# Post-norm layer with routed experts on one core: the first token group's normalisation is split over two engines and its root moved ahead of a weight piece

## The chip, the cores and the metric

The kernel runs on one NeuronCore of a Trainium2 chip. Five engines work on their own instruction streams, each in order, and meet at semaphores: TensorE (PE), VectorE (DVE), ScalarE (ACT), GpSimd (POOL) and SyncE (SP), which here issues the loads and stores. Times are device microseconds of one execution. The kernel before took 388.74 us (median of 3 runs, 385.66 to 391.03); the execution that was profiled took 384.4 us, of which 382.7 us are the span of the trace.

## The reference

```python
# x: (2, 2048, 256) float32
qkv = einsum(x, w_qkv);  q, k, v = thirds of qkv
agent = q @ w_conv1                                     # one number per token
agent_attn = softmax_c((agent * scale) @ k)             # one row per batch
agent_v = softmax_n(v @ agent_attn) @ v                 # one row per batch
agent_tok = softmax(agent[:, :, None], axis=-1)         # over an axis of length 1
x = layernorm(x + agent_tok * agent_v[:, None, :])      # first norm
scores = softmax(x @ gate_w.T);  top 2 of 8 experts per token
z = sum over the two experts of score * (W2_e @ (y * silu(g)))   # y, g = halves of W1_e @ x
z = z + shared gated MLP (Ws1: 768 x 256, Ws2: 256 x 384)
out = layernorm(x + z)                                  # second norm
```

## The kernel before, in words

The 4096 tokens lie as 32 tiles of 128 rows (`xs`), 16 tiles per batch element; four tiles make a **group**, so there are eight groups. The kernel has three parts. The first computes the attention rows: dot products on VectorE (`dots`), weighted sums and small products on TensorE. The second goes group by group through the first norm, the gate, the shared MLP and the routing: per group, ScalarE computes squares (`statistics`), GpSimd the rough inverse root (`rough_rstd`), VectorE one Newton step (`inverse_std`, which counts `s_rs` up by two), ScalarE the normalised rows `x2` (`normalise`), TensorE eight 128 x 128 transposes into banks 0 and 1 (`transposes`), ScalarE the high half `xthi` (`rows_hi`), VectorE the low half `xtlo` (`rows_lo`), TensorE the gate logits (`logits_of`) and the products of the shared MLP (`first_layer`, `second_layer`). GpSimd then scatters the group's rows to the experts' regions in HBM. The third part runs 36 pairs of expert blocks and the second norm.

All float32 operands of the products are held as a high and a low half. The weights arrive in ten **pieces**: SP loads piece n into one of three ring buffers, ScalarE writes its high half (`high(n)`, which waits for the load and counts `s_whi`), GpSimd its low half (`low(n)`, which waits for `s_whi` and counts `s_wlo`). `room_for(n)` lets SP load piece n only when `s_wlo` has reached n - 2, that is when `low(n - 3)` is done, since both use the same buffer. Pieces 2 to 5 are 128 x 1536 numbers, 6 to 9 are 128 x 1024; pieces 8 and 9 (`w2rhi`, `w2rlo`) come in two transfers each.

No scheduler orders anything: each engine's order is the order of the calls in its block. Around the change these orders are, on ScalarE, `statistics(0)`, `channel_exp(1)`, `high(6)`, `high(7)`, `normalise(0)`, `rows_hi(0)`, `high(8)`, `statistics(1)`, `high(9)`, the load of the Silu table, then the groups, of which the first instruction is `silu(0, 0)`; on GpSimd `low(3)`, `low(4)`, `low(5)`, `rough_rstd(0)`, `token_softmax(1)`, `low(6)`, `low(7)`, `low(8)`, `rough_rstd(1)`, `low(9)`; on VectorE `channel_sum(1)`, `inverse_std(0)`, `token_reciprocal(1)`, `channel_spread(1)`, two additions of the attention row, a copy, four dots of batch element 1 (`token_logits(1, range(0, 4))`), `rows_lo(0)`, and then `group(0)`: `route`, `product(0, 0)`, `inverse_std(1)`, more dots, `hidden_lo(0, 0)`, `product(0, 1)` and so on. `channel_spread(1)` writes `wide[1]`, which the last small product of TensorE ahead of the transposes reads (L715).

Of the kernel before, what the change touches and what calls it, by code (L numbers as in the profile page):

```python
# [23 lines left out]
ALU = mybir.AluOpType  # L24
ACT = mybir.ActivationFunctionType
# [4 lines left out]
P = 128  # L30
B, N, C = 2, 2048, 256
TB = N // P
NT = B * TB
KC = C // P
# [4 lines left out]
G = 4  # L39
# [25 lines left out]
def post_norm_layer(nc, x, w_qkv, w_kv_t, w_conv, gate_t, w1_t, w2_t, ws1_t, ws2_t, out):  # L65
# [3 lines left out]
    with ExitStack() as ctx:  # L69
# [3 lines left out]
        def sem(name):  # L73
            return ctx.enter_context(nc.semaphore(name))
# [5 lines left out]
        xs = sb("xs", [P, NT, C])  # L80
# [128 lines left out]
        s_add, s_nm, s_sq = sem("att_added"), sem("ln1_mean"), sem("ln1_squares")  # L209
        s_row0, s_row1 = sem("value_row0"), sem("value_row1")  # L210

        s_x2, s_xtp, s_xhi, s_xt = sem("x2"), sem("x2t_psum"), sem("x2t_hi"), sem("x2t")
        s_rs, s_vareps = sem("ln1_rstd"), sem("ln1_var_eps")
        s_lg, s_m = sem("logits"), sem("chosen")
# [168 lines left out]
        def _(pool):  # L383
# [28 lines left out]
            def low(n):  # L412

                pool.wait_ge(s_whi, n + 1)
                pool.tensor_tensor(LO[n], RAW[n], HI[n].bitcast(F32), ALU.subtract).then_inc(s_wlo, 1)  # L415
# [6 lines left out]
            def token_softmax(b):  # L422

                pool.wait_ge(s_trc, b + 1)
                pool.tensor_tensor(tok[:, b, :], tok[:, b, :], tok2[:, b, :], ALU.mult).then_inc(s_tok, 1)

            def rough_rstd(g):

                tiles = slice(g * G, (g + 1) * G)
                pool.wait_ge(s_sq, (g + 1) * G)  # L430
                pool.tensor_scalar(vareps[:, tiles], square[:, tiles], 1.0 / C, EPS, ALU.mult, ALU.add).then_inc(s_vareps, 1)
                pool.wait_ge(s_vareps, g + 1)
                pool.tensor_tensor(rough[:, tiles], vareps[:, tiles], half[:], ALU.pow).then_inc(s_newton[0], 1)
# [8 lines left out]
            token_shift(1)  # L442
            low(3)
            low(4)
            low(5)
            rough_rstd(0)
            pool.wait_ge(s_rs, 2)
            token_softmax(1)
            low(6)
            low(7)  # L450
            low(8)
# [62 lines left out]
        def _(act):  # L514
            def high(n):

                act.wait_ge(s_raw[n], 16 * DMAS[n])
                act.activation(HI[n], RAW[n], ACT.Copy).then_inc(s_whi, 1)
# [44 lines left out]
            statistics(0)  # L563
            channel_exp(1)
            high(6)
            high(7)

            def normalise(g):

                act.wait_ge(s_rs, 2 * g + 2)  # L570
                if g >= 2:
                    act.wait_ge(s_sc[g % 2], 16 * K * G * (g // 2))
                    act.wait_ge(s_zev[1], g - 1)
                for t in range(G):
                    tile = g * G + t
                    ins = act.activation(x2[g % 2][:, t, 0:C], xs[:, tile, :], ACT.Identity,
                                         bias=minus[:, tile:tile + 1], scale=rstd[:, tile:tile + 1])
                ins.then_inc(s_x2, 1)
# [16 lines left out]
                act.wait_ge(s_bxp, j + 1)  # L595
                act.activation(bxhi[j % 2], bank_x[j % 2], ACT.Copy).then_inc(s_bxhi, 1)  # L596

            normalise(0)
            rows_hi(0)
            high(8)  # L600
            statistics(1)
# [86 lines left out]
        def _(pe):  # L688
# [81 lines left out]
            pe.wait_ge(s_glo, 1)  # L770
            pe.wait_ge(s_wlo, 2)

            def transposes(g):
                pe.wait_ge(s_x2, g + 1)
                for k in range(KC):
                    for t in range(G):
                        mm = pe.transpose(banks[k][:, t * P:(t + 1) * P], x2[g % 2][:, t, k * P:(k + 1) * P], ident[:])
                    mm.then_inc(s_xtp, 1)
# [92 lines left out]
                                          xq[j // 2 % 2][:, (2 * j + b) % 4, k * P:(k + 1) * P], ident[:])  # L871
                mm.then_inc(s_bxp, 1)

            transposes(0)
            for g in range(NG):
                group(g)
            pe.wait_ge(s_wlo, PIECES)
# [47 lines left out]
        def _(vec):  # L925
# [37 lines left out]
            def channel_sum(b):  # L963
                vec.wait_ge(s_act[b], act_at("exp"))
                vec.reciprocal(small[:, b, 1:2], small[:, b, 1:2]).then_inc(s_dve[b], 1)
# [38 lines left out]
            def inverse_std(g):  # L1004

                tiles = slice(g * G, (g + 1) * G)
                vec.wait_ge(s_newton[0], g + 1)
                vec.tensor_tensor(rn[:, 1, :], rough[:, tiles], rough[:, tiles], ALU.mult).then_inc(s_newton[1], 1)
                vec.wait_ge(s_newton[1], g + 1)
                vec.tensor_tensor(rn[:, 1, :], vareps[:, tiles], rn[:, 1, :], ALU.mult).then_inc(s_newton[2], 1)  # L1010
                vec.wait_ge(s_newton[2], g + 1)
                vec.tensor_scalar(rn[:, 1, :], rn[:, 1, :], -0.5, 1.5, ALU.mult, ALU.add).then_inc(s_newton[3], 1)
                vec.wait_ge(s_newton[3], g + 1)
                vec.tensor_tensor(rstd[:, tiles], rough[:, tiles], rn[:, 1, :], ALU.mult).then_inc(s_rs, 1)
                vec.wait_ge(s_rs, 2 * g + 1)
                vec.tensor_tensor(minus[:, tiles], nmean[:, tiles], rstd[:, tiles], ALU.mult).then_inc(s_rs, 1)
# [37 lines left out]
            channel_max(1)  # L1054
            layer_norm(1, range(0, 2))
            channel_sum(1)
            inverse_std(0)
            token_reciprocal(1)
            channel_spread(1)
            layer_norm(1, range(2, G))  # L1060
            vec.tensor_copy(row0[:], banks[6][:, 0:C]).then_inc(s_row0, 1)
            token_logits(1, range(0, 4))

            def rows_lo(g):

# [212 lines left out]
                    add_routed_input(g, u)  # L1278

            rows_lo(0)  # L1280
            for g in range(NG):
                group(g)

# [141 lines left out]
```

## Time and profile before

| what | value |
|---|---|
| median of 3 runs | 388.74 us (385.66 to 391.03) |
| profiled execution | 384.4 us, span 382.7 us |
| busy PE, PEld | 308.8 us (81%), 277.3 us (72%) |
| busy DVE, ACT, POOL | 259.7 us (68%), 195.5 us (51%), 198.7 us (52%) |
| chain that ended last, by engine | PE 53%, POOL 14%, DVE 13%, DMA 10%, issue 5%, ACT 3% |
| mean granted TensorE clock | 0.917 of full |

The share of an engine is taken over stages with different limits: the third part keeps TensorE nearly full, while in the stretch from about 38 to 72 us, where the change lies, TensorE waits, and the order of small steps on four engines decides. That stretch is read from the chain of waits and from the engines' timelines. In a timeline a row is start, duration, engine, line, operation, and in brackets how long the engine sat idle before it and which engine ended that.

### The profile page before, as it was taken

The page shows a single profiled execution, that of the slowest core. Times are in us where ns is not written, and L with a number is a line of the kernel's source. Part 1 is how long each engine was busy: PE and PEld are TensorE (multiplying, and loading weights), DVE is VectorE, ACT ScalarE, POOL GpSimd, SP SyncE. Part 2 cuts the span into 40 slices and gives each one's busy share as a digit, 9 for nine tenths or more (in the row PEclk, how much of TensorE's full clock was granted, in tenths as well). Part 3 has the DMA queues.
Part 4 walks back from the last instruction along what each step waited for, and adds up shares of the span by engine and source line. Part 5 has one row for each costly group of instructions (what it writes and reads, how often), then busy time and mean ns, then how long its engine had stood idle before and what let it go on. Part 6 is the DMA issues. An engine that isn't in the chain of part 4 may idle for free.

```text
span 382.7 us, 7454 instructions
## 1 busy us (share of the span) xinstructions
PE 308.8 (81%) x2080; PEld 277.3 (72%) x2080; DVE 259.7 (68%) x1032; ACT 195.5 (51%) x428; POOL 198.7 (52%) x213
## 2 busy tenths in 40 slices
PE   3657589789999989999999999999999999940000
PEld 2324377659898877988989999999999999930000
DVE  2884548756768697765898677766677777966044
ACT  1045765744547364462345665665655556576205
POOL 3069870727374663754714545544544576885200
PEclk9967759999999999999999999999999999995555
DMA  7967460212021215312544443344444599997994
GB/s 228 380 215 234 113 170 2 81 33 87 30 100 45 85 71 145 110 50 85 175 111 133 152 139 116 126 131 137 134 143 123 129 235 253 201 211 227 238 194 164
DMA packets 30486, 54.88 MB, mean 143 GB/s; under 512 B 4848, under 2 KB 21616, under 8 KB 30448
## 3 DMA queue, kind: packets, MB, share of 16 engines
q0 software_dynamic: 8832, 26.55, 24.7%
q1 hardware_dynamic: 21616, 27.86, 24.5%
q8 instruction: 19, 0.31, 0.4%
q14 instruction: 19, 0.16, 0.1%
HBM read 29.87 MB, written 24.53 MB: 142 GB/s over the span
## 4 chain that ended last, share of the span: by engine, by line
PE 53%; POOL 14%; DVE 13%; DMA 10%; issue 5%; ACT 3%; SPq 2%; ACTq 0%; POOLq 0%
PE bank L896 16%; PE bank L802 12%; PE bank L918 9%; DMA xs<-rows_out 5%; POOL rows_in L459 4%; PE bank L820 4%; PE bank L905 3%; PE bank L870 3%; DMA stage<-ws_t 3%; POOL rows_out L494 3%; POOL w1lo L415 3%; PE bank L787 3%; DVE mix L1213 1%; DVE xs L1001 1%; DVE htlo L1218 1%
## 5 line engine op out<-in xcount | busy, mean ns | idle before, releaser
L494 POOL DMA_INDIRECT rows_out<-stage,place x72 | 69.9, 971 | 71.0 <-ACT stage L656 57.9
L459 POOL DMA_INDIRECT rows_in<-x,slot x64 | 66.3, 1036 | 62.4 <-DVE slot L1111 45.4
L896 PE MATMUL bank<-w1hi,xthi 128*128 x144 | 39.8, 358 | 1.1 <-DVE xtlo L1229 1.1
L642 ACT ACTIVATE stage<-bank 128x384 f32<-128x384 f32 x36 | 17.7, 491 | 44.9 <-PE bank L896 44.9
L656 ACT ACTIVATE stage<-bank,weight 128x256 f32<-128x256 f32 x72 | 30.2, 471 | 17.6 <-PE bank L918 17.6
L588 ACT ACTIVATE mix<-bank 128x512 f32<-128x512 f32 x24 | 14.3, 595 | 46.2 <-PE bank L802 46.2
L896 PE MATMUL bank<-w1lo,xthi 128*128 x144 | 36.7, 336 | 0.0
L896 PE MATMUL bank<-w1hi,xtlo 128*128 x144 | 36.7, 335 | 0.0
L1229 DVE TENSOR_TENSOR xtlo<-bank,xthi 128x512 fp32r<-128x512 f32 x36 | 24.8, 688 | 14.8 <-ACT xthi L596 14.3
L802 PE MATMUL bank<-xthi,ws1hi 128*128 128x512 f32 x96 | 32.0, 416 | 2.0 <-DVE xs L1224 2.0
L1325 DVE TENSOR_TENSOR stage<-bank,stage 128x384 f32<-128x384 f32 x36 | 20.0, 556 | 16.7 <-ACT stage L642 16.7
L802 PE MATMUL bank<-xtlo,ws1hi 128*128 128x512 f32 x96 | 30.3, 397 | 0.0
L802 PE MATMUL bank<-xthi,ws1lo 128*128 128x512 f32 x96 | 30.3, 397 | 0.0
L820 PE MATMUL bank<-ws2hi,hthi 128*128 128x256 f32 x96 | 27.8, 290 | 1.8 <-DVE htlo L1218 1.8
L1213 DVE TENSOR_TENSOR mix<-bank,mix 128x512 f32<-128x512 f32 x24 | 16.5, 689 | 17.4 <-ACT mix L588 17.4
L820 PE MATMUL bank<-ws2lo,hthi 128*128 128x256 f32 x96 | 26.7, 279 | 0.0
L820 PE MATMUL bank<-ws2hi,htlo 128*128 128x256 f32 x96 | 26.7, 278 | 0.0
L941 DVE CUSTOM_DVE_ANT_0 junk<-xs,bank 128x256 f32<-128x256 f32 x64 | 22.9, 416 | 5.2 <-DMA xs<-x 3.0
L896 PEld LDWEIGHTS bank<-w1hi,xtlo 128*128 128x128 f32 x144 | 26.1, 188 | 0.0
L896 PEld LDWEIGHTS bank<-w1lo,xthi 128*128 128x128 f32 x144 | 26.0, 188 | 0.0
L896 PEld LDWEIGHTS bank<-w1hi,xthi 128*128 128x128 f32 x144 | 24.0, 189 | 2.0 <-issue 1.8
L918 PE MATMUL bank<-w2hi,hthi 128*128 x72 | 23.2, 322 | 1.1 <-ACT stage L656 1.1
(221 smaller groups left out, 874.1 us busy)
## 6 DMA issues: line engine op xcount, KB each, us to landing
stage<-rows_in SPq DMA_DIRECT2D x72, 133.0 KB, 2.2
xs<-rows_out POOLq DMA_DIRECT2D x16, 512.0 KB, 7.3
xs<-x SPq DMA_DIRECT2D x8, 512.0 KB, 8.3
out<-xs SPq DMA_DIRECT2D x7, 512.0 KB, 5.6
stage<-w_t SPq DMA_DIRECT2D x8, 384.0 KB, 3.9
rows_in<-clear SPq DMA_DIRECT2D x16, 133.0 KB
rows_out<-stage,place POOLq DMA_INDIRECT x72, 2.4
stage<-w_t SPq DMA_DIRECT2D x2, 512.0 KB, 3.9
```

Of the source, the lines that this page charges most:

```text
L459: pool.indirect_dma_start(rows_in[0:E * CAP, :], bass.IndirectOffsetOnAxis(slot[:, q * G + t, k:k + 1], 0), x2[q % 2][:, t, :], None).then ...
L494: pool.indirect_dma_start(rows_out[:, :], bass.IndirectOffsetOnAxis(place[:, 2 * j + b:2 * j + b + 1], 0), by[j % 4][:, b * C:(b + 1) * C] ...
L642: act.activation(bsg[j % 2], bank_h[j % 2][:, :, H:F], ACT.Silu).then_inc(s_bsg, 1)
L656: ins = act.activation(by[j % 4][:, b * C:(b + 1) * C], bank_y[:, b * C:(b + 1) * C], ACT.Copy, scale=weight[:, j // 2 % 2, at_w:at_w + 1])
L802: mm = pe.matmul(bank[:], w[:, k, o:o + P], xt[:, k, :], start=(a == 0), stop=(a == len(steps) - 1))
L820: mm = pe.matmul(bank[:, (t % 2) * C:(t % 2 + 1) * C], ht[:, m, t * P:(t + 1) * P], w[:, m, :], start=(t % 2 == 0 and m == 0 and a == 0), ...
L896: mm = pe.matmul(bank_h[j % 2][:, b, 0:F], bx[j % 2][:, (2 * b + k) * P:(2 * b + k + 1) * P], w[:, bass.ds(e, 1), k, :], start=(a == 0), s ...
L918: mm = pe.matmul(bank_y[:, b * C:(b + 1) * C], ht, w[:, bass.ds(e, 1), :], start=(a == 0), stop=(a == len(steps) - 1))
L941: vec.tensor_tensor_reduce(junk[:, nth % 2, :], xs[:, tile, :], row, 1.0, 0.0, ALU.mult, ALU.add, dst[:, b, t:t + 1]).then_inc(s_dot, 1)
L1213: vec.tensor_tensor(prod[buf(g, m)], banks[4 + 2 * buf(g, m)][:], sg[buf(g, m)], ALU.mult).then_inc(s_pr, 1)
L1229: vec.tensor_tensor(bxlo[j % 2], bank_x[j % 2], bxhi[j % 2].bitcast(F32), ALU.subtract).then_inc(s_bx, 1)
L1325: vec.tensor_tensor(bprod[j % 2][:, :, 0:H], bank_h[j % 2][:, :, 0:H], bsg[j % 2], ALU.mult).then_inc(s_bpr, 1)
```

## The change

Five things change, all of them in the first group.

- GpSimd: `rough_rstd(0)` and `token_softmax(1)` come ahead of `low(5)`. The wait ahead of `token_softmax(1)` is now for both VectorE tiles of the new normalisation instead of for `s_rs`.
- ScalarE normalises tiles 0 and 1 of group 0 only, each with its own count, and does so ahead of `high(7)` instead of behind it.
- VectorE normalises tiles 2 and 3 itself (`tensor_scalar`, behind `inverse_std(0)`); `channel_spread(1)` comes ahead of `inverse_std(0)`.
- TensorE transposes group 0 tile by tile (`first_transposes`), each tile behind its own count, instead of one half of the channels after the other behind one count. The later groups' count `s_x2` starts one lower, as group 0 no longer raises it.
- VectorE's four dots `token_logits(1, range(0, 4))` come behind `rows_lo(0)` instead of ahead of it.

```diff
@@ gpsimd @@
             low(3)
             low(4)
+            rough_rstd(0)
+            pool.wait_ge(s_first[1], 2)
+            token_softmax(1)
             low(5)
-            rough_rstd(0)
-            pool.wait_ge(s_rs, 2)
-            token_softmax(1)
             low(6)
@@ scalar @@
             high(6)
-            high(7)
...
-            normalise(0)
+            act.wait_ge(s_rs, 2)
+            for t in range(2):
+                act.activation(x2[0][:, t, 0:C], xs[:, t, :], ACT.Identity, bias=minus[:, t:t + 1],
+                               scale=rstd[:, t:t + 1]).then_inc(s_first[0], 1)
+            high(7)
             rows_hi(0)
             high(8)
@@ tensor @@
+            def first_transposes():
+                for t in range(G):
+                    pe.wait_ge(s_first[t // 2], t % 2 + 1)
+                    for k in range(KC):
+                        mm = pe.transpose(banks[k][:, t * P:(t + 1) * P], x2[0][:, t, k * P:(k + 1) * P], ident[:])
+                        if t == G - 1:
+                            mm.then_inc(s_xtp, 1)
+
             def transposes(g):
-                pe.wait_ge(s_x2, g + 1)
+                pe.wait_ge(s_x2, g)
...
-            transposes(0)
+            first_transposes()
@@ vector @@
             channel_sum(1)
+            channel_spread(1)
             inverse_std(0)
+            vec.wait_ge(s_rs, 2)
+            for t in range(2, G):
+                vec.tensor_scalar(x2[0][:, t, 0:C], xs[:, t, :], rstd[:, t:t + 1], minus[:, t:t + 1], ALU.mult,
+                                  ALU.add).then_inc(s_first[1], 1)
             token_reciprocal(1)
-            channel_spread(1)
             layer_norm(1, range(2, G))
             vec.tensor_copy(row0[:], banks[6][:, 0:C]).then_inc(s_row0, 1)
-            token_logits(1, range(0, 4))
...
             rows_lo(0)
+            token_logits(1, range(0, 4))
             for g in range(NG):
                 group(g)
```

GpSimd before, from the second `token_shift` to the last low half (`w1lo`, `w2lo`, `w2rlo` are the outputs of `low`, `vareps` and `rough` of `rough_rstd`, `tok` of the token softmax):

```order
L420 TENSOR_TENSOR tok<-stage 128x16
L415 TENSOR_TENSOR w1lo<-stage,w1hi 128x1536 x3
L431 TENSOR_SCALAR vareps<-square 128x4
L433 TENSOR_TENSOR rough<-vareps,half 128x4
L425 TENSOR_TENSOR tok<-tok 128x16
L415 TENSOR_TENSOR w2lo<-stage,w2hi 128x1024 x2
L415 TENSOR_TENSOR w2rlo<-stage,w2rhi 128x1024
L431 TENSOR_SCALAR vareps<-square 128x4
L433 TENSOR_TENSOR rough<-vareps,half 128x4
L415 TENSOR_TENSOR w2rlo<-stage,w2rhi 128x1024
```

and now:

```order
L421 TENSOR_TENSOR tok<-stage 128x16
L416 TENSOR_TENSOR w1lo<-stage,w1hi 128x1536 x2
L432 TENSOR_SCALAR vareps<-square 128x4
L434 TENSOR_TENSOR rough<-vareps,half 128x4
L426 TENSOR_TENSOR tok<-tok 128x16
L416 TENSOR_TENSOR w1lo<-stage,w1hi 128x1536
L416 TENSOR_TENSOR w2lo<-stage,w2hi 128x1024 x2
L416 TENSOR_TENSOR w2rlo<-stage,w2rhi 128x1024
L432 TENSOR_SCALAR vareps<-square 128x4
L434 TENSOR_TENSOR rough<-vareps,half 128x4
L416 TENSOR_TENSOR w2rlo<-stage,w2rhi 128x1024
```

The third of the three `w1lo` pieces, `low(5)`, now stands behind the root and the token softmax, and everything that follows it on this engine stands behind it as before.

ScalarE before, from the last weighted row of the attention to the first Silu (`w2hi`, `w2rhi` are outputs of `high`, `x_0` is the normalised group, `mix` the output of `silu(0, 0)`):

```order
L530 ACTIVATE att,small<-bank,small 128x256
L518 ACTIVATE w2hi<-stage 128x1024 x2
L576 ACTIVATE x_0<-xs,minus,rstd 128x256 x4
L584 ACTIVATE xthi<-bank 128x512 x2
L518 ACTIVATE w2rhi<-stage 128x1024
L543 ACTIVATE nmean<-rowsum 128x4
L548 ACTIVATE squares,square<-xs,nmean 128x256 x4
L518 ACTIVATE w2rhi<-stage 128x1024
L603 ACT_TABLE_LOAD
L588 ACTIVATE mix<-bank 128x512
```

and now:

```order
L531 ACTIVATE att,small<-bank,small 128x256
L519 ACTIVATE w2hi<-stage 128x1024
L600 ACTIVATE x_0<-xs,minus,rstd 128x256 x2
L519 ACTIVATE w2hi<-stage 128x1024
L584 ACTIVATE xthi<-bank 128x512 x2
L519 ACTIVATE w2rhi<-stage 128x1024
L544 ACTIVATE nmean<-rowsum 128x4
L549 ACTIVATE squares,square<-xs,nmean 128x256 x4
L519 ACTIVATE w2rhi<-stage 128x1024
L607 ACT_TABLE_LOAD
L588 ACTIVATE mix<-bank 128x512
```

Two of the four normalising instructions are gone and the other two stand between the two `w2hi` pieces; from `xthi` on, the order is the one of before.

VectorE before, from the reciprocal of the channel softmax to the low halves (the dots appear as pairs of `L941` rows, four pairs):

```order
L965 RECIPROCAL small<-small 128x1
L1008 TENSOR_TENSOR rn<-rough 128x4
L1010 TENSOR_TENSOR rn<-vareps,rn 128x4
L1012 TENSOR_SCALAR rn<-rn 128x4
L1014 TENSOR_TENSOR rstd<-rough,rn 128x4
L1016 TENSOR_TENSOR minus<-nmean,rstd 128x4
L997 RECIPROCAL tok<-tok 128x16
L970 TENSOR_SCALAR x_1<-bank,small 128x256
L1001 SCALAR_TENSOR_TENSOR xs,rowsum<-bank,tok,xs 128x256 x2
L1061 COPY row<-bank 128x256
L941 ISA junk,lv<-xs,bank 128x256
```

and now:

```order
L977 RECIPROCAL small<-small 128x1
L982 TENSOR_SCALAR x_1<-bank,small 128x256
L1020 TENSOR_TENSOR rn<-rough 128x4
L1022 TENSOR_TENSOR rn<-vareps,rn 128x4
L1024 TENSOR_SCALAR rn<-rn 128x4
L1026 TENSOR_TENSOR rstd<-rough,rn 128x4
L1028 TENSOR_TENSOR minus<-nmean,rstd 128x4
L1073 TENSOR_SCALAR x_0<-xs,rstd,minus 128x256 x2
L1009 RECIPROCAL tok<-tok 128x16
L1013 SCALAR_TENSOR_TENSOR xs,rowsum<-bank,tok,xs 128x256 x2
L1077 COPY row<-bank 128x256
L1083 TENSOR_TENSOR xtlo<-bank,xthi 128x512 x2
```

The spread of `x_1` (that is `wide[1]`) stands ahead of the Newton step, the two new normalising instructions behind it, and the low halves follow the copy directly, with the four dots behind them.

## Rows read from the trace of the kernel before

**Rows 1.** Chain of waits, 20 to 75 us: start us, us, engine, output, line.

```profile
31.36 10.40 POOL w1lo L415 x3
...
42.13 1.05 POOL rough L433
...
44.69 2.08 PE bank L715 x4
46.76 1.72 PE bank L777 x8
...
49.88 3.58 PE bank L787 x16
53.46 4.37 PE bank L802 x12
...
58.49 0.69 DVE mix L1213
...
69.80 1.20 DVE xtlo L1068 x2
```

**Rows 2.** Timeline of ACT, 38 to 60 us.

```profile
40.52 0.19 ACT L548 ACTIVATION_READ_ACCUMULATOR squares<-xs,nmean 128x1 f32 x1
...
44.20 2.08 ACT L576 ACTIVATE x<-xs,minus,rstd 128x256 f32<-128x256 f32 x4 [0.89 <-DVE minus L1016]
...
47.65 0.60 ACT L584 ACTIVATE xthi<-bank 128x512 fp32r<-128x512 f32 x1 [1.38 <-PE bank L777]
...
49.00 1.05 ACT L518 ACTIVATE w2rhi<-stage 128x1024 fp32r<-128x1024 f32 x1
...
52.15 1.04 ACT L518 ACTIVATE w2rhi<-stage 128x1024 fp32r<-128x1024 f32 x1
53.21 1.28 ACT L603 ACT_TABLE_LOAD   x1
57.85 0.60 ACT L588 ACTIVATE mix<-bank 128x512 f32<-128x512 f32 x1 [3.36 <-PE bank L802]
```

**Rows 3.** Timeline of PE, 41 to 42 us and 60 to 76 us.

```profile
41.21 0.71 PE L728 MATMUL bank<-ones,att 1*128 1x128 f32 x4 [1.33 <-ACT att L530]
...
67.84 0.38 PE L820 MATMUL bank<-ws2hi,hthi 128*128 128x256 f32 x1 [1.81 <-DVE htlo L1218]
```

**Rows 4.** Timeline of DVE, 44 to 60 us.

```profile
44.24 0.39 DVE L970 TENSOR_SCALAR x<-bank,small 128x256 f32<-128x256 f32 x1
...
49.14 0.69 DVE L1068 TENSOR_TENSOR xtlo<-bank,xthi 128x512 fp32r<-128x512 f32 x1 [0.16 <-ACT xthi L584]
...
54.87 0.16 DVE L1085 FIND_INDEX8 i<-x,logits 128x8 uint32<-128x8 f32 x1
54.95 1.33 DVE L1087 COPY x<-token 128x4 f32<-128x4 f32 x1
...
59.09 0.15 DVE L1008 TENSOR_TENSOR rn<-rough 128x4 f32<-128x4 f32 x1
```

**Rows 5.** Groups by line and shape, DVE: busy us, mean ns of one, idle before.

```profile
L1396 DVE TENSOR_SCALAR xs<-xs,ln2t 128x256 f32<-128x256 f32 x2 | 0.7, 409 | 0.0
```

**Rows 6.** Busy us (x instructions) of PE, PEld, DVE, ACT, POOL by window, PEclk, DMA share, GB/s.

```profile
43.00:56.00 13.00, 9.90 (x34) 8.42 (x35) 7.48 (x36) 8.92 (x19) 10.78 (x8) 0.50 0.68 166
59.20:73.00 13.80, 10.55 (x71) 8.65 (x71) 12.38 (x54) 8.34 (x15) 4.58 (x4) 1.00 0.09 31
```

**Rows 7.** Timeline of SP's queue, 41.5 to 42.2 us: issue of piece 8.

```profile
41.79 1.39 SPq L333 DMA_DIRECT2D stage<-w_t  x2
```

**Rows 8.** Timeline of POOL, 44 to 57 us.

```profile
44.65 4.72 POOL L415 TENSOR_TENSOR w2lo<-stage,w2hi 128x1024 fp32r<-128x1024 f32 x2
...
53.85 2.40 POOL L415 TENSOR_TENSOR w2rlo<-stage,w2rhi 128x1024 fp32r<-128x1024 f32 x1
```

**Rows 9.** View of line L333 (issues of pieces 8 and 9).

```profile
DMA to landing us min/median/max: 3.5/4.0/4.4
```

**Rows 10.** View of line L1087 (eight copies, one per group): duration ns min/median/max, first and last start.

```profile
L1087 DVE COPY x<-token x8: 149/154/1327, 55.0 to 176.0; 128x4 f32<-128x4 f32 x8
```

More of the change, by code:

```diff
@@ L210, in post_norm_layer @@
         s_row0, s_row1 = sem("value_row0"), sem("value_row1")
+        s_first = [sem(f"first_tiles_{n}") for n in ("scalar", "vector")]
         s_x2, s_xtp, s_xhi, s_xt = sem("x2"), sem("x2t_psum"), sem("x2t_hi"), sem("x2t")
```

## The prediction

> **What bounds the kernel now.** I read the page first: TensorE is busy 81% of the span, but in the slices of the page's second part it falls to 5 and 7 tenths between 38 and 77 us, where the change lies, so a mean says nothing here. The chain of waits for that stretch [rows 1] then gives the links in order: the weight piece `low(5)`, the last of three that end at 41.76; the root, up to 43.18; the last small product of the attention at 44.69; the eight transposes, up to 48.48; the gate logits from 49.88; the first twelve products of the shared MLP, up to 57.83; then, from `product(0, 0)` at 58.49 to the low halves of group 1 at 69.80, an unbroken run of VectorE. What counts at the end is therefore one moment: when `silu(0, 0)` on ScalarE hands its result to VectorE. It starts at 57.85. The third view, ScalarE's timeline [rows 2], shows what else leads to that moment: piece 8 at 49.00, the squares of group 1, piece 9 at 52.15, the table load, which ends at 54.49, and then 3.36 us of idleness that TensorE ends. So two paths meet at `silu(0, 0)`, and ScalarE's own has 3.36 us to spare. The reader is to see that a lead on TensorE's path is worth something only while those 3.36 us last.
>
> **TensorE's path.** `low(5)` leaves the place ahead of the root. Three pieces take 10.40 us, 3.47 each [rows 1], so `low(4)` ends at 38.29 and the root waits for the squares, which end at 40.71 [rows 2]. From the end of the piece to the end of the root it was 1.42 us (41.76 to 43.18); now 40.71 + 1.42 = 42.13, a lead of 1.05. The Newton step cannot use all of it: `channel_spread(1)` stands ahead of it now. It needs a TensorE product that ends at 41.92 [rows 3] and takes 0.39 [rows 4], so Newton starts at about 42.35 and ScalarE, 1.02 later as before (43.18 to 44.20), at 43.37, a lead of 0.83. One normalising instruction takes 2.08 / 4 = 0.52 us on ScalarE [rows 2], so tiles 0 and 1 are there at 43.89 and 44.41. VectorE's two cost 0.41 each: the row for the same operation at the same size is that of the last two output tiles [rows 5]; they end at 44.19. TensorE starts the small product at 42.39 instead of 44.69, since its operand is written earlier; at the 2.08 us of before it ends at 44.47, when all four tiles are there. "Tile by tile" is then worth next to nothing, and I price it at zero. Eight transposes at the 1.72 of before end at 46.19. Before, the first half of the channels was copied from 47.65 on [rows 2], 0.8 us ahead of the second; now the two come 0.2 apart, so the two copies to `xthi` queue, which costs about 0.3: the logits start at 46.19 + 1.40 + 0.3 = 47.89 instead of 49.88 (1.40 is 48.48 to 49.88). ScalarE's `high(7)` lies between and is over at 44.41 + 1.05 = 45.5, before the first copy is due. The four dots move from a place where VectorE had time to one beside the logits (3.58 us [rows 1]), and cost nothing at either. TensorE would thus release `silu(0, 0)` at 57.83 - 2.0 = 55.8; its clock is at half speed in this whole stretch, 0.50 from 43 to 56 us [rows 6], and I assume no change there, as a faster one would not matter for what follows.
>
> **ScalarE's path, which takes the gain.** Piece 8 is loaded into the buffer of piece 5, so SP waits for `low(5)`. Before, the load was issued at 41.79 [rows 7], right behind `low(5)`. Now `low(5)` starts behind VectorE's two tiles (44.19) and the token softmax. From the end of VectorE's last step to the next piece it was 0.45 us (44.20 [rows 2] to 44.65 [rows 8]); so it starts at 44.6, ends at 48.07, and the load goes out at 48.10, 6.3 us later. It lands 4.4 us after its first issue, the longest of the four shown [rows 9], at 52.5. `high(8)`, which found its data waiting at 49.00, now starts at 52.5: 3.5 us late. All that follows on ScalarE shifts by as much: the squares of group 1, `high(9)` at 55.65 (its own load goes out behind `low(6)` at 50.4 and is there at about 55), the table load up to 58.0. `silu(0, 0)` starts at 54.49 + 3.5 = 58.0: the slack of 3.36 is eaten and 0.14 more. Bounds: with 3.5 us from the second of the two issues, 0.7 behind the first, it is -0.06; with 4.4 from the second, +0.84.
>
> **A wait on VectorE.** On GpSimd, `low(8)`, the second root and `low(9)` hang on `high(8)` too, and `low(9)`, before at 53.85 to 56.25 [rows 8], now stands at 57.35 to 59.75. VectorE's second Newton step, at 59.09 before [rows 4], when GpSimd had nothing to do, comes at 59.23 and falls into it. No row shows such a step beside a weight piece. The nearest one is the copy at 54.95: it took 1.33 us, its seven like 0.15 [rows 10], and ended with `low(9)` [rows 4, 8]; a search instruction just ahead of it, beside the same piece, took its usual 0.16, and the low half from PSUM at 49.14, beside another piece, its usual 0.69 [rows 4]. The Newton step reads and writes SBUF only, as the copy does, so I take the copy's case: it stands until 59.75, 0.52 us. The lower end is nothing. The Trainium skill, "SBUF — State Buffer", section "Who interferes with whom", says that an instruction of VectorE with two SBUF inputs, as this one has, contends with one of GpSimd that reads SBUF, and that the loser waits for the whole of the other. By that rule the sum is +0.66; if only copies and their like were held, it is +0.14. The VectorE tiles of the new normalisation meet no piece, as GpSimd waits for them; the copy that lost 1.33 us comes at about 53 now, and nothing waits for it.
>
> **Sum.** 0.14 + 0.52 = +0.66, with ends at -0.1 and +1.4. From 58 us on VectorE sets the pace up to 70 us and everything behind it shifts as a whole. The profiled execution would go from 384.4 to about 385.1. It lies 4.3 us under the median shown, and the runs differ by 5.4 among themselves, more than any term here. As a base I take the middle between the median, 388.74, and the mean of the four executions shown, 387.46: 388.1, and forecast 388.8.
>
> **Rivals.**
> *The Newton step isn't held* (chance 0.2): the sum is +0.14, 388.2. For it speaks the search instruction, against it the copy.
> *The lead arrives* (0.22): `silu(0, 0)` starts when TensorE is ready, at 55.8, or part of the way; full, that is -2.0, 386.1. It needs piece 8 in place by 50.3, when by the count above it lands at 52.5 [rows 8, 9]. For it speaks that the length of several hand-offs here is mine, and that a piece on GpSimd beside less VectorE work could be quicker; against it the count itself, `low(5)` behind VectorE's tiles.
> *TensorE's clock falls again* (0.08, the other side): TensorE, early with the products of hidden chunk 1 (over at about 58.3), must wait for `product(0, 0)` at 59.3 to free a bank. If that idle microsecond lets the clock fall to 1.2 GHz, the 10.55 us of work from 59.2 to 73 us, done at full clock now [rows 6], become 21.1 where the whole stretch is slow, 7.3 more than its 13.8 us hold, and 15.8 where half of it is, 2.0 more: 390.1 to 395.4. It decides if the clock in that stretch is under 1. Against it: an idle 1.81 us in the same stretch [rows 3] leaves it at 1.00 [rows 6].
> *The forecast itself* has 0.5.
>
> **Numbers.** The forecast's own ends with about 2 us of scatter for a median of few runs are 386.1 to 391.4; down to 385.3 the lead case is taken in for most of its part; the slow clock stays outside. About 2%, 7.8 us, is what a measurement of this kernel can tell from no change; no case but the worst slow clock comes near. Faster by over 2%: 0.03; within 2%: 0.94; slower by over 2%: 0.03.
>
> **What would show it.** In the changed profile: root over at about 42.1; ScalarE's two tiles from 43.4; the logits from 47.9; piece 8's load issued at 48.1 and `high(8)` idle before it until 52.5, ended by the DMA; `silu(0, 0)` at 58.0 directly behind the table load, with no wait for TensorE; Newton of group 1 stretched to the end of the last piece at 59.7; clock 1.00 from 59 to 73. I am wrong if `high(8)` starts before 51, if `silu(0, 0)` still waits for TensorE, or if the time saved survives at 70 us.

## The result, and the profile after

The changed kernel takes 390.67 us (median of 23 runs, 388.06 to 395.14), the kernel before 386.25 us (median of 23 runs, 382.7 to 391.03). The ratio is 1.0111, with a 95% interval of 1.0082 to 1.0140: the change costs 4.3 us. That is within 2%, inside the range forecast, and more than six times the +0.66 us of the sum. The forecast time, 388.8, is nearer than the step was, because its base, 388.1, lay 1.85 us too high.

The rows below are those of a second trace of the same code (span 386.6 us, mean granted clock 0.915), because the execution first profiled after the change (394.61 us), like those profiled of two experiments (GpSimd's order alone undone, the wait at 58 us filled; of these only rows ahead of 72 us are used), was a slow one, over 1.5% above the fastest of its kernel, and the ratios leave such executions out. In the comparison with the trace of before, note that the squares of group 0 end at 41.07 us here and at 40.71 there [rows 2]: 0.36 us of every time below was there before the change begins.

The chain of waits (start us, us, engine, output, line), which answers [rows 1]:

```profile
41.58 1.23 PE bank L732 x4
...
45.48 3.46 POOL w1lo L416
48.96 0.73 SPq L334
49.70 0.04 issue
49.74 4.40 DMA stage<-w_t
...
57.42 0.95 ACT w2rhi L519
58.39 1.28 ACT L607
59.68 0.61 ACT mix L588
60.31 0.69 DVE mix L1228
...
72.00 1.20 DVE xtlo L1083 x2
```

Of the gate logits and the shared products, which led to `silu(0, 0)` before [rows 1], nothing is left in it. The chain runs from the last weight piece on GpSimd, `low(5)`, through the load of piece 8 to ScalarE's `high(8)`, the squares, `high(9)` and the table load (L607). ScalarE's timeline says the same from the other side:

```profile
44.22 1.09 ACT L600 ACTIVATE x<-xs,minus,rstd 128x256 f32<-128x256 f32 x2 [1.75 <-DVE minus L1028]
...
54.16 1.06 ACT L519 ACTIVATE w2rhi<-stage 128x1024 fp32r<-128x1024 f32 x1 [6.10 <-DMA stage<-w_t]
...
59.68 0.60 ACT L588 ACTIVATE mix<-bank 128x512 f32<-128x512 f32 x1
```

In [rows 2] `high(8)` ran at 49.00 with its data there, and `silu(0, 0)` waited 3.36 us for TensorE. Now `high(8)` waits 6.10 us for the load, and `silu(0, 0)` waits for nothing: it starts as the table load ends.

GpSimd, from the first root on:

```profile
41.44 1.04 POOL L434 TENSOR_TENSOR rough<-vareps,half 128x4 f32<-128x4 f32 x1
45.26 0.22 POOL L426 TENSOR_TENSOR tok<-tok 128x16 f32<-128x16 f32 x1 [2.78 <-DVE tok L1009]
45.44 3.49 POOL L416 TENSOR_TENSOR w1lo<-stage,w1hi 128x1536 fp32r<-128x1536 f32 x1
...
59.07 2.37 POOL L416 TENSOR_TENSOR w2rlo<-stage,w2rhi 128x1024 fp32r<-128x1024 f32 x1
```

and VectorE beside the pieces:

```profile
52.39 1.30 DVE L1102 COPY x<-token 128x4 f32<-128x4 f32 x1
...
60.31 0.69 DVE L1228 TENSOR_TENSOR mix<-bank,mix 128x512 f32<-128x512 f32 x1 [6.20 <-ACT mix L588]
60.92 0.54 DVE L1020 TENSOR_TENSOR rn<-rough 128x4 f32<-128x4 f32 x1
61.50 0.16 DVE L1022 TENSOR_TENSOR rn<-vareps,rn 128x4 f32<-128x4 f32 x1
```

The copy (L1102) stands 1.30 us and ends at 53.69, with the second `w2lo` piece (53.66). The Newton step of group 1 (L1020), 0.15 us in [rows 4], takes 0.54 beside `low(9)`, which ends at 61.44. The step after it, begun when the piece is over, takes 0.16. The Trainium skill, "SBUF — State Buffer", section "Who interferes with whom", says that a VectorE instruction with two SBUF inputs contends with a GpSimd instruction that reads SBUF, for a pair of ports that one of the two holds alone. This trace agrees: begun at 60.92, inside the piece, it took 0.54 us and ended with it, against 0.16.

TensorE:

```profile
41.58 1.22 PE L732 MATMUL bank<-ones,att 1*128 1x128 f32 x4 [1.33 <-ACT att L531]
...
48.95 0.39 PE L799 MATMUL bank<-gate,xthi 128*128 128x16 f32 x2 [1.80 <-DVE xtlo L1083]
...
61.06 0.94 PE L814 MATMUL bank<-xthi,ws1hi 128*128 128x512 f32 x2 [2.85 <-DVE mix L1228]
61.80 1.05 PE L814 MATMUL bank<-xtlo,ws1hi 128*128 128x512 f32 x2
```

The windows (busy us with instructions of PE, PEld, DVE, ACT, POOL; then granted clock, DMA share, GB/s), which answer [rows 6]:

```profile
43.00:56.00 13.00, 10.83 (x44) 8.85 (x45) 8.54 (x42) 4.93 (x10) 9.11 (x5) 0.69 0.42 96
56.00:60.00 4.00, 2.21 (x15) 1.56 (x13) 0.00 (x0) 3.97 (x9) 3.83 (x4) 1.00 1.02 226
60.00:64.00 4.00, 2.94 (x8) 2.32 (x9) 3.55 (x17) 3.10 (x7) 1.45 (x1) 0.68 0.01 3
...
76.00:84.00 8.00, 8.00 (x65) 5.95 (x65) 4.05 (x26) 3.31 (x10) 4.78 (x6) 1.00 0.24 82
144.00:150.00 6.00, 4.11 (x12) 3.27 (x13) 3.94 (x23) 0.00 (x0) 4.58 (x6) 0.73 0.60 163
```

Behind 60 us the clock falls twice in this trace: from about 61 to 65 us, behind a wait of TensorE of 2.85 us, and around 146 us, behind a wait of 2.04 us. In the trace of before both places were at 1.00.

### The profile page after: what moved, and what is told of

The parts are those of the page before. It is cut to its first block, busy times and chain, and to the rows that moved or that the text cites. A ratio compares the mean times of both kernels' runs of the same rounds, so it can differ in the third digit from the quotient of the medians.

```text
span 392.9 us, 7454 instructions
## 1 busy us (share of the span) xinstructions
PE 320.0 (81%) x2080; PEld 285.2 (73%) x2080; DVE 260.6 (66%) x1034; ACT 194.1 (49%) x426; POOL 198.6 (51%) x213
## 4 chain that ended last, share of the span: by engine, by line
PE 55%; DVE 15%; POOL 10%; DMA 8%; issue 6%; ACT 4%; SPq 0%; ACTq 0%; POOLq 0%; DVEq 0%
PE bank L908 16%; PE bank L814 11%; PE bank L930 9%; DMA xs<-rows_out 4%; POOL rows_in L460 4%; PE bank L832 4%; PE bank L917 3%; PE bank L882 3%; PE bank L707 3%; POOL rows_out L495 3%; PE bank L799 2%; DVE xs L1013 2%; DMA xs<-x 1%; DVE mix L1228 1%; DMA stage<-w_t 1%
## 5 line engine op out<-in xcount | busy, mean ns | idle before, releaser
L814 PE MATMUL bank<-xthi,ws1hi 128*128 128x512 f32 x96 | 34.8, 447 | 4.7 <-DVE mix L1228 2.8
L814 PE MATMUL bank<-xtlo,ws1hi 128*128 128x512 f32 x96 | 32.7, 424 | 0.0
L814 PE MATMUL bank<-xthi,ws1lo 128*128 128x512 f32 x96 | 32.4, 421 | 0.0
L814 PEld LDWEIGHTS bank<-xthi,ws1hi 128*128 128x128 f32 x96 | 18.7, 210 | 8.0 <-DVE mix L1228 2.9
```

The source lines that it names most:

```text
L814: mm = pe.matmul(bank[:], w[:, k, o:o + P], xt[:, k, :], start=(a == 0), stop=(a == len(steps) - 1))
```

## Experiments

"The loss" below is the 1.0111 of the changed kernel. All ratios are to the kernel before, with 95% intervals. Where starts of `silu(0, 0)` are compared across traces, the number in brackets is the distance from the start of the first squares of group 0, which takes out what came earlier (before: 57.85 (19.22); changed, second trace: 59.68 (20.68)).

### Only GpSimd's order undone

```diff
             low(4)
+            low(5)
             rough_rstd(0)
             pool.wait_ge(s_first[1], 2)
             token_softmax(1)
-            low(5)
```

> The changed kernel with GpSimd's order of before (low(5) ahead of the root), all else as changed. Theory A (the loss starts with the load of piece 8, which hangs on low(5)): the load goes out at about 41.8 us again, high(8) on ScalarE finds its data, silu(0,0) waits for TensorE and starts at about 56.5, some 1.3 us earlier than before; no idle TensorE ahead of the third hidden chunk, no fall of its clock between 58 and 75 us; time 0.5 to 1.5 us under before. Theory B (the loss comes from the other parts: work added to VectorE, transposes by tile, dots moved): 2 to 4 us over before, as in the changed kernel.

Ratio 1.0008 (0.9973 to 1.0043): the loss is gone, and the gain that was expected is not there. Its rows on ScalarE and TensorE (timelines):

```profile
48.84 1.06 ACT L519 ACTIVATE w2rhi<-stage 128x1024 fp32r<-128x1024 f32 x1
...
58.79 0.60 ACT L588 ACTIVATE mix<-bank 128x512 f32<-128x512 f32 x1 [2.94 <-PE bank L814]
```

```profile
49.84 0.60 PE L799 MATMUL bank<-gate,xthi 128*128 128x16 f32 x2 [1.79 <-DVE xtlo L1083]
...
57.69 1.05 PE L814 MATMUL bank<-xthi,ws1lo 128*128 128x512 f32 x2
58.55 0.94 PE L814 MATMUL bank<-xthi,ws1hi 128*128 128x512 f32 x2
```

Piece 8 is there in time, and ScalarE waits for TensorE again, 2.94 us against 3.36 [rows 2]. In this trace TensorE's products run at half clock up to 58.5 us (1.05 us for a pair that takes 0.62 at full clock), and that uses up the early start: `silu(0, 0)` comes 18.89 us behind the squares, 0.33 less than before.

### Only the late load, put into the kernel before

```diff
                 if n >= 3:
-                    sp.wait_ge(s_wlo, n - 2)
+                    sp.wait_ge(s_wlo, 8 if n == 8 else n - 2)
```

> The kernel before, with one wait changed: the load of piece 8 goes out behind low(7) instead of low(5), at about 49.4 us instead of 41.8. Theory A: it lands at 53.5 to 54.5, high(8) is 4.5 to 5.5 late, silu(0,0) starts 1.2 to 2.2 later than before and the Newton step may be held up to 1 us by low(9); TensorE has no lead here, so it does not idle and its clock stays up: 1.5 to 3 us over before. Theory B: no change.

Ratio 1.0112 (1.0077 to 1.0147). Timelines of SP's queue, ScalarE and VectorE:

```profile
49.56 2.71 SPq L333 DMA_DIRECT2D stage<-w_t  x4
```

```profile
54.64 1.06 ACT L518 ACTIVATE w2rhi<-stage 128x1024 fp32r<-128x1024 f32 x1 [5.38 <-DMA stage<-w_t]
...
60.17 0.60 ACT L588 ACTIVATE mix<-bank 128x512 f32<-128x512 f32 x1
```

```profile
61.41 0.52 DVE L1008 TENSOR_TENSOR rn<-rough 128x4 f32<-128x4 f32 x1
```

The old normalisation, the old order on every compute engine, and piece 8 issued at 49.56 instead of 41.79 [rows 7]: the same loss, with the same signs in the trace, a ScalarE that waits for the load and a Newton step held by `low(9)`. It is more than the 1.5 to 3 us expected, and TensorE's clock did not stay up as expected either: it is at 0.73 from 61 to 65 us, behind a wait of 2.22 us. Piece 9 and eight stores of zero rows stand behind piece 8 in SP's order and go out late with it, as in the changed kernel; the next experiment, in which they are 1.9 us late and piece 8 is not, speaks against them as the cost. With the run above this settles the cause: taking the late load out of the change takes the loss away, and putting it alone into the kernel before brings it.

### The load freed in another way

Piece 8 goes to a buffer that no earlier piece uses (a part of `mix`), and piece 9 to that of piece 5; `product(0, 0)`, which writes into that part, waits for `low(8)`.

```diff
-        RAW = [ring[n % 3][:, 0:HI[n].shape[1]] for n in range(PIECES)]
+        RAW = [ring[n % 3][:, 0:HI[n].shape[1]] for n in range(8)]
+        RAW += [mix[:, 2:4, :].rearrange("p n t -> p (n t)"), ring[2][:, 0:HI[9].shape[1]]]
...
-                if n >= 3:
-                    sp.wait_ge(s_wlo, n - 2)
+                if n == 8:
+                    sp.wait_ge(s_pe[1], pe_at("logits"))
+                elif n >= 3:
+                    sp.wait_ge(s_wlo, 6 if n == 9 else n - 2)
...
+                if (g, m) == (0, 0):
+                    vec.wait_ge(s_wlo, 9)
```

> The changed kernel with piece 8 loaded into half of the tile that holds the products (free from 40 us) and piece 9 into the third ring buffer, so that neither high(8) nor silu(0,0) hangs on a load behind low(5) as before. Theory A: piece 8 issued at about 40 us, high(8) at 48, silu(0,0) at about 56.3, 1.5 us earlier than before; but low(9) then starts at 57.2, right when VectorE's Newton step of group 1 is due, which is held until 59.6: 0 to 0.6 us over before, no fall of TensorE's clock between 58 and 75 us. If weight pieces on GpSimd do not hold VectorE: 1.5 us under before. Theory B: 2 to 4 us over before.

SP's queue (timeline):

```profile
40.80 1.39 SPq L337 DMA_DIRECT2D mix<-w_t  x2
48.97 1.25 SPq L337 DMA_DIRECT2D stage<-w_t  x2
```

Piece 8 is early; piece 9 and the stores behind it (from 50.27) are 1.9 us later than before (47.06 and 48.36). Ratio 1.0010 (0.9972 to 1.0048), within what was forecast: the loss of the changed kernel is gone. `silu(0, 0)` starts at 56.22 (16.70), 4 us nearer to the squares than in the changed kernel and 2.5 us nearer than before, and up to `silu(1, 0)` at 78.34 most of that is given back (22.12 us between the two, 19.93 before). VectorE and GpSimd (timelines):

```profile
52.16 3.90 DVE L1105 COPY x<-token 128x4 f32<-128x4 f32 x1
...
57.46 2.36 DVE L1023 TENSOR_TENSOR rn<-rough 128x4 f32<-128x4 f32 x1
```

```profile
48.88 4.78 POOL L419 TENSOR_TENSOR w2lo<-stage,w2hi 128x1024 fp32r<-128x1024 f32 x2
53.58 2.45 POOL L419 TENSOR_TENSOR w2rlo<-mix,w2rhi 128x1024 fp32r<-128x1024 f32 x1
...
57.37 2.42 POOL L419 TENSOR_TENSOR w2rlo<-stage,w2rhi 128x1024 fp32r<-128x1024 f32 x1
```

The Newton step now falls at the start of `low(9)` instead of its end and stands 2.36 us, to 59.82, when the piece ends at 59.79.

### The last piece held back until the Newton step is done

```diff
             rough_rstd(1)
+            pool.wait_ge(s_rs, 4)
             low(9)
```

in the changed kernel,

> The changed kernel with one wait added: GpSimd starts low(9) only when VectorE's Newton step of group 1 is done. Theory A: silu(0,0) stays late at about 59.4 us, but the first Newton instruction takes 0.16 instead of 0.51; low(9) moves to about 61.1 to 63.5, where it may hold the low half hidden_lo(0,0); 0.4 us under the changed kernel at best, so 3.5 to 4.5 us over before. If the hold on VectorE were the main loss: as before.

and in the version with other buffers:

> The kernel with the other buffers for pieces 8 and 9 and the same wait of low(9) for the Newton step of group 1. Theory A with the hold by weight pieces: silu(0,0) at 56.2 us as there, the Newton step 0.95 us long in all instead of 3.1, so VectorE's dots start at 58.5 instead of 60.6; low(9) may hold hidden_lo(0,0) by 0.4; 1 to 2 us under before. If the hold had not cost time in that kernel: no change to it, as before.

The first has 1.0063 (1.0017 to 1.0108), 2.4 us over before, where 3.5 to 4.5 were expected; its interval overlaps that of the changed kernel. The second has 1.0066 (1.0020 to 1.0112), where 1 to 2 us less than before were expected: without the hold it is no faster than with it (1.0010, and the intervals overlap). The Newton step takes 0.15 us in both, so the hold is gone as meant. In the first, the piece moves to 61.98 to 64.39 and holds the low half of the hidden rows instead (0.99 us against 0.68), and from `silu(0, 0)` at 59.72 to the low halves at 71.87 it takes 12.15 us against 11.95 in the kernel before. In the second, `silu(0, 0)` waits for TensorE again, whose clock was at 0.50 from 48 to 57.7 us in this trace:

```profile
57.77 0.60 ACT L592 ACTIVATE mix<-bank 128x512 f32<-128x512 f32 x1 [2.00 <-PE bank L818]
```

Measured from the squares, it is then level with the kernel before up to `silu(4, 0)` (90.62 us against 90.63) and loses 2.5 us at group 5, where the clock is at 0.50 from 144 to 150 us: `silu(5, 0)` starts 20.03 us behind `silu(4, 0)`, 17.53 in the trace of before.

The first also shows the clock falling at another place. TensorE's timeline, after waits of 1.81 and 1.44 us:

```profile
75.23 0.39 PE L800 MATMUL bank<-gate,xthi 128*128 128x16 f32 x2
75.47 0.57 PE L800 MATMUL bank<-gate,xtlo 128*128 128x16 f32 x2
...
80.31 1.05 PE L815 MATMUL bank<-xthi,ws1lo 128*128 128x512 f32 x2
```

This costs 3 us by `silu(1, 0)`: 83.18, 23.46 behind `silu(0, 0)`, against 20.31 in the second trace of the changed kernel and 19.93 before.

### The wait at 58 us filled

Twelve idle products of 512 columns into banks 0 and 1, behind the places of group 0, so that TensorE stays busy until `product(0, 0)` frees its bank.

```diff
                 places(g)
+                if g == 0:
+                    for n in range(12):
+                        pe.matmul(banks[n % 2], ws1hi[:, 0, 0:P], xthi[:, 0, :], start=True, stop=True)
```

> The changed kernel with twelve idle products of 512 columns put on TensorE behind the placing of group 0, where it waits 2.8 us; their results are overwritten. Theory A with the clock as its second half: silu(0,0) stays late at 59.4 and the Newton step held, which is 2.0 us; the clock stays at 2.4 GHz from 58 to 75 us; time about 2 us over before instead of 4.3. If the clock is not part of it: 4 us over before, or more by the work added. If the clock is all of it: as before.

Ratio 1.0140 (1.0085 to 1.0194, over five runs): no gain. TensorE's timeline:

```profile
57.69 3.01 PE L846 MATMUL bank<-xthi,ws1hi 128*128 128x512 f32 x12
60.99 0.74 PE L814 MATMUL bank<-xthi,ws1hi 128*128 128x512 f32 x2 [0.29 <-DVE mix L1231]
61.57 0.63 PE L814 MATMUL bank<-xtlo,ws1hi 128*128 128x512 f32 x2
```

The clock stays at 1.00 from 56 to 71 us, as meant, and the low halves of group 1 come at 71.88, 12.27 us behind `silu(0, 0)`; with the clock at half it was 12.32. So in these traces the first fall of the clock costs nothing: VectorE sets the pace of this stretch.

### The changed kernel again, and with three waits filled

The first is the changed kernel unaltered. The second has the twelve products above, and products that add zeros to a bank in use: four ahead of the second chunk's products of group 0, two within the token maximum.

```diff
+            def fill(count):
+                for _ in range(count):
+                    pe.matmul(banks[4 + 2 * buf(0, 1)][:, 0:C], ident[:], clear[:, 0:C], start=False, stop=False,
+                              skip_group_check=True)
...
                 pe.wait_ge(s_dve[b], dve("lmax"))
...
+                if b:
+                    fill(2)
                 pe.wait_ge(s_dve[b], dve("mrow"))
...
+                if g == 0:
+                    fill(4)
                 pe.wait_ge(s_ht, hidden(g, 1) + 1)
```

> The changed kernel once more, unaltered, for a second trace. Theory: its loss is the late load of piece 8 and no more; in an undisturbed execution the low halves of group 1 come 2 to 2.7 us later than in the kernel before (71.7 to 72.4 us), TensorE's clock stays at 1.00 from 71 to 84 us and silu(1,0) starts at 80 to 80.5 us. Rival: the clock's second fall, seen in the first trace from 71 to 84 us (silu(1,0) at 85.14), belongs to the changed kernel in every execution; then it is there again.

> The changed kernel with idle products in all three of TensorE's waits between 58 and 73 us (12 behind the places of group 0 as in the earlier run, 4 that add zeros ahead of the second chunk's products, 2 in the token maximum). Theory of the clock: the second fall follows those waits, so with them filled the clock is 1.00 from 58 to 84 us, silu(1,0) starts at 80 to 80.5 us, and where the changed kernel itself shows the fall the time is up to 4 us less. Rival: the loss sits in the late load, before; then the time is that of the changed kernel to within 1 us, ratio 1.008 to 1.014.

The changed kernel: 1.0099 (1.0048 to 1.0150), and the trace shown above, with the clock at 1.00 from 68 to 84 us and `silu(1, 0)` at 79.99. The fall that the first trace had there (`silu(1, 0)` at 85.14) does not belong to every execution. With three waits filled: 1.0033 (0.9995 to 1.0072), whose interval lies below that of the run with only the first wait filled, and below the 1.0082 to 1.0140 of the changed kernel over its 23 runs, but overlaps that of the ten runs of the changed kernel measured beside it (1.0048 to 1.0150). `silu(0, 0)` is still late, at 57.83 (20.20); the clock is at 1.00 from 58 to 84 us, and `silu(1, 0)` comes 20.36 us behind, 20.31 in the second trace of the changed kernel, where there is thus nothing to be gained. So filling the two later waits is likely worth something, but these traces do not show where. The trace of the held-back piece, above, shows a fall at the place; how often it falls there in the kernel as it was changed, they can't say.

### Idle products around the attention's end, and in group 5

TensorE's waits from 38 to 49 us filled with idle products into bank 7: in the kernel before (26 of them), and in the change with GpSimd's order undone (18, with the counts 6, 5, 2, 5).

```diff
                 rows_to_columns(banks[3][:, 0:C], grow[b]).then_inc(s_pe[b], 1)
+                if b:
+                    pe.wait_ge(s_whi, 1)
+                    fill(6)
...
             def token_row(b):
+                if b:
+                    fill(5)
                 pe.wait_ge(s_act[b], act_at("exp"))
...
                 mm.then_inc(s_pe[b], 1)
+                if b:
+                    fill(10)
                 pe.wait_ge(s_dve[b], dve("col"))
...
             transposes(0)
+            fill(5)
```

> The kernel before with idle products (26 of 512 columns, into a bank that nobody reads then) in the waits of TensorE between the attention's last small products and behind the first transposes. If the clock at 1.2 GHz from 43 to 56 us is what keeps TensorE's path long: logits and first products of the shared MLP take 4.6 us instead of 8.0, silu(0,0) then starts where ScalarE is ready, at 54.5 to 55 us; with up to 0.6 us of hold on the Newton step, 2 to 3 us under before. If the clock does not follow, or the idle products delay the small ones: as before, or up to 2 us over.

> The changed kernel with GpSimd's order of before and with idle products (18) in TensorE's waits as far as they are left. Theory that the lead of the split normalisation was lost to the clock: silu(0,0) starts at 54.5 to 55.5, where ScalarE is ready, 2 to 3 us under before and no better than the kernel before with idle products. If the lead is lost to something else: as before.

0.9978 (0.9940 to 1.0016) and 0.9999 (0.9950 to 1.0049): neither gains the 2 to 3 us expected. `silu(0, 0)` comes at 55.87 (16.29) and 55.07 (15.74), 2.0 and 2.8 us earlier than before by the clock time and 2.9 and 3.5 by the distance, and groups 1 to 4 keep that. At group 5 all or most of it is lost (147.00 and 146.18 against 146.79). Windows of the second:

```profile
136.00:144.00 8.00, 6.18 (x35) 5.44 (x34) 6.46 (x33) 1.67 (x8) 6.32 (x8) 0.71 0.51 160
144.00:150.00 6.00, 6.00 (x28) 4.65 (x27) 2.39 (x8) 2.23 (x5) 0.44 (x1) 0.82 0.43 117
```

In this one TensorE waits 1.82 us ahead of the shared products of group 5, and the first of them run at half clock (1.05 us a pair). Eight products more, in that wait, were added to both:

```diff
                 logits_of(g)
+                if g == 5:
+                    for _ in range(8):
+                        pe.matmul(banks[3][:, C:2 * C], ws1hi[:, 0, 0:P], ws1hi[:, 0, 0:C], start=True, stop=True)
                 first_layer(g, 0)
```

> The change without its order on GpSimd, with idle products around the end of the attention as in the earlier run, and 8 more ahead of the shared products of group 5, where that run waited 1.8 us at 139 to 141 us and the clock then fell. If the clock holds at 1.00 there, silu of group 5 starts at about 143.5 us instead of 146.18 and the gain of 2.8 us at 67 us reaches the end: 383.5 us, ratio 0.993. Rival: the clock falls elsewhere, or what follows waits for the transfers of the experts' rows: ratio 0.998 to 1.002.

> The kernel before, without any part of the change, with the idle products of the earlier run around the end of the attention, and with the 8 ahead of the shared products of group 5. It tells whether the gain of the last combination (ratio 0.9945) is the idle products' alone. Theory: most of it is; silu(0,0) starts 2 us earlier than in the kernel before (as it did with the first products alone, 55.87 us), silu of group 5 at about 145 us, ratio 0.993 to 0.997. Rival: the split normalisation carries the gain, the clock alone none; ratio 0.998 to 1.002.

0.9945 (0.9902 to 0.9988) for the change without its GpSimd order, and 0.9911 (0.9871 to 0.9950) for the kernel before without any of the change. Both beat both kernels. The second, at 382.38 us (median of 9 runs) against 386.11 beside it, has the lowest ratio here, though the intervals of the two overlap. Its windows and its ScalarE:

```profile
43.00:56.00 13.00, 11.83 (x62) 9.33 (x61) 7.96 (x44) 9.86 (x21) 11.07 (x8) 1.00 0.72 168
...
144.00:150.00 6.00, 6.00 (x37) 4.96 (x36) 5.00 (x20) 4.22 (x8) 0.82 (x2) 1.00 0.44 123
```

```profile
51.95 1.06 ACT L518 ACTIVATE w2rhi<-stage 128x1024 fp32r<-128x1024 f32 x1 [0.61 <-DMA stage<-w_t]
...
54.32 0.60 ACT L588 ACTIVATE mix<-bank 128x512 f32<-128x512 f32 x1
```

With the clock at 1.00 where it was 0.50 [rows 6], `silu(0, 0)` starts at 54.32 behind the table load: the whole slack of 3.36 us is cashed in, and `silu` of group 5 starts at 143.29 against 146.79, 3.5 us earlier. The gain in time, 3.4 us, needs nothing of the change; the split normalisation adds nothing that these runs can show. The eight products at group 5 were not run alone, so how the 3.4 us divide between the two places is not shown.

## Why the prediction was right, and where it was not

**What bounds, and the mechanism: held.** Two paths meet at `silu(0, 0)`; the load of piece 8 hangs on `low(5)`; its delay takes ScalarE's slack and somewhat more. All of that stands in the chain of waits above. The runs with the load alone late (1.0112) and with GpSimd's order alone undone (1.0008) show it.

**ScalarE's term, +0.14: mis-sized; it was +1.83 (59.68 against 57.85), 1.68 us past the forecast's 58.0.** The miss has two parts. `low(5)` started at 45.44, not 44.6: 0.36 us of that was there at the squares already, and 0.5 is the small product of TensorE (L732), priced at the 0.71 us of [rows 3] and 1.22 us long here, at half clock. `channel_spread(1)`, the Newton step and GpSimd hang on it. That half us differs from execution to execution: with one wait filled and with three, whose code is the same up to there, the product took 0.71 us, and `silu(0, 0)` came 20.22 and 20.20 us behind the squares instead of 20.68, 1.0 us more than before instead of 1.46. Then the load: `high(8)` started 5.20 us behind the first issue (48.96 to 54.16), not 4.4. The chain shows why: the second of the piece's two transfers is issued 0.74 us later and takes 4.40. The bounds of the prediction had this case of the load, as +0.84; the value taken was the wrong one. The whole path, 1.8 us (see the sum, below), lies outside the ends of the sum, -0.1 to +1.4. From `high(8)` to `silu(0, 0)` it was 5.52 us, as counted (5.5).

**The Newton step, +0.52: it was held, and for 0.39 us.** 0.54 us where it took 0.15, to the end of the piece, as the copy's case said.

**TensorE's lead: half of it.** The logits start at 48.95, not 47.89. The small product behind `channel_spread(1)` (L719) started at 43.37, not 42.39, for the same 0.36 and the same half-clock product ahead of it; the eight transposes took the 1.72 us forecast (45.44 to 47.16). Its own release of `silu(0, 0)` would have been at about 55.3 (forecast 55.8), as its clock rose at about 54 us. As forecast, that bought nothing.

**"Clock 1.00 from 59 to 73 us": missed, in the part that was a rival.** The clock fell behind the wait for `product(0, 0)`, as that rival said, with a chance of 0.08. Its price, 2 us or more, was wrong, though 390.67 lies in the range that it gave: in this stretch VectorE sets the pace, and the run with the wait filled is no faster. What the forecast didn't see is that the clock can fall again further on, where TensorE does set the pace.

**The sum, +0.66 against +4.3.** Besides ScalarE's term, the step that failed is "everything behind it shifts as a whole": in the second trace it holds up to group 4 and not behind. At the low halves of group 1 the changed kernel is 2.2 us late (72.00 against 69.80 [rows 1]), of which 0.36 lies ahead of the change: some 1.8 us are the path, 1.46 by `silu(0, 0)` and 0.37 behind it. The rest comes later, and from the clock where a trace shows it: in the second trace of the changed kernel at group 5 (`silu(5, 0)` 3.7 us late, 2.1 at group 2). But the kernel before with the late load shows no fall there and loses as much over its runs, though in its own trace the delay at the last group is 2.6 us (`silu(7, 0)` at 180.05 against 177.44). Nor does the fall at group 5 belong to the changed kernel alone. In four traces where piece 8 is not late (the other buffers with and without the wait, and the two with products around the attention's end alone) `silu(5, 0)` starts 19.7 to 20.0 us behind `silu(4, 0)`. It was 19.10 in the changed kernel and 17.53 in the one trace of before, whose 384.4 us lie under the median of that kernel. That the late load brings the whole loss is shown; that the 2 us beyond the path are the clock, at places that differ from execution to execution, is the reading that fits the filled runs (1.0140 with one wait filled, 1.0033 with three), and no more: it isn't settled.

**The median.** The base was put at 388.1, between a median of three runs and a mean of four; over 23 runs the kernel before has 386.25. That error and the small sum have opposite signs, so 388.8 came within 1.9 us of 390.67. That nearness is luck: of the 4.3 us that the change costs, the sum had 0.66.

## What to carry to other kernels

Before moving work past a step that frees a buffer, follow that buffer to the load that waits for it, and compare the delay with the slack of whoever reads the load; count from the first issue to the end of the last transfer of the piece. Small steps on TensorE cost what its clock of that moment makes them cost (a pair of the shared products 1.05 us or 0.62, a small product 1.22 or 0.71), and the clock can differ between two executions of the same code. Where TensorE idles at half clock ahead of a stretch that it bounds, idle products in its waits were worth 3.4 us; look for the next such wait too, or the gain is lost there.

## What the runs showed of the hardware

- The copy of 128 x 4 on VectorE, 0.15 us alone, stood 3.90 us beside two weight pieces that followed each other on GpSimd (52.16 to 56.06; the second ended at 56.03): a piece that began later than the copy still went ahead of it.
- The same wait of 2.0 us of TensorE ahead of the shared products of group 5 left the clock at 1.00 in the trace of the kernel before with the late load and was followed by half clock in the changed kernel's second trace (0.73 from 144 to 150 us).
- A clock fallen to half cost nothing from 61 to 65 us, where VectorE set the pace, and 3 us from 75 to 82 us, where TensorE did.
